# Attention and expert routing in one kernel: choice in three pieces, later ranks and reciprocal, an earlier k load

## The chip, the cores and the metric

The kernel runs on one core of a Trainium2 chip. The metric is the device time of one execution in microseconds. Times inside an execution come from one profiled execution and count from the first instruction of its span.

## The reference

Input is `x` of shape (16, 512, 128). Two layers follow, each added to its input and normalized over the last axis. The first is causal attention with 16 heads over a latent of 64; the second is a layer of eight experts of which each token takes the best two.

```python
logits = einsum('bthl,bsl->bhts', q_lat, latent_k) / sqrt(64)      # causal mask, softmax over s
out = heads.reshape(b, t, h * d) @ Wout.T
x = layernorm(x + out)
logits = xt @ w_gate                                               # 8 experts
top_logits, sel = top_k(logits, 2);  probs = softmax(top_logits)
h = silu(xt @ w1[e]) * (xt @ w3[e]);  y = h @ w2[e]                # all e
out = sum over the two chosen of y[sel] * probs
x = layernorm(x + out)
```

## The kernel before

Attention is computed in steps, one for each of the 16 batches, with two steps of lead-in and one after the last. Each engine has its own program, written out by hand; a step of an engine's program is `step(b)`, and inside it the names `far`, `nxt`, `prev` and `done` are the batches two ahead, one ahead, one behind and two behind. In one step the kernel projects q and k of `far`, takes row maxima of `nxt`, computes scores, exponentials and attention of `b`, projects the heads of `prev` out, and routes `done` to its experts. After the steps come 144 jobs of 128 rows each for the experts, and the last additions and normalizations.

A step is cut into 4 quads `g` of 4 heads, and a quad into 10 units `k` on TensorE and ScalarE. TensorE writes scores for one unit (line 688), ScalarE takes the exponential (line 972) and both go on with two buffers. For the row maxima, TensorE fills a second pair of buffers in two units (lines 713, 738, 740) and VectorE reduces it (line 1195, `max_unit`), five maxima `m` to a quad. GpSimd clears the future in the exponentials (line 584, five slots `v` to a quad), and TensorE attends the quad before (line 765) at units 4, 5, 7 and 9. An engine works through its list in order: what waits holds all behind it.

Work that is not part of this beat is put at places `(g, k)`, `(g, m)` or `(g, v)` of the lists:

- The parts of q and k are stored to DRAM by SP (line 402) and loaded back as stacks by ScalarE's queue (`load_stack`, line 944), which first waits until all three stores have landed. The q stack is loaded at (1, 4), the k stack at (2, 0).
- The choice of experts is made on VectorE behind maximum (1, 2): `choose_largest`, `choose_index` and `choose_mark` one behind the other (lines 1128 to 1149). TensorE counts ranks from it at (1, 9) (`count_ranks`, lines 791 to 797), VectorE reads them at (2, 0) (`rank`) and makes the rows and shares at (2, 1) (`place_rows`, `place_shares`). ScalarE makes the odds at (1, 8).
- GpSimd sends the rows of `done` to their experts' places with eight scatters (line 627), at the last eight slots of a step.
- The denominators are loaded by SP when the last heads have landed (line 424), inverted on VectorE at (2, 2) (line 1274), stored and loaded back spread out (`store_recip`, lines 413 and 416, SP waits between the two), and GpSimd multiplies the heads with them at (3, 1) (line 612). TensorE projects the product out at (3, 7) (line 808).
- The row maxima of `nxt` are combined on VectorE after quad 2 (lines 1347 to 1351) and transposed by TensorE at (3, 4) (line 849). Behind the next maximum, (3, 0), VectorE copies attended heads (line 1304), and the next attention group on TensorE waits for that copy.
- Eight stores of padding rows are issued by SP in step 15, behind the loads of the heads (line 431).

Of the kernel before, what the change touches and what calls it, by code (L numbers as in the profile page):

```python
# [66 lines left out]
def build(nc, hidden, Wq, Wk_down, Wv_down, q_to_latent, v_up, Wout, w_gate, w1, w3, w2, out):  # L67
    B, T, E = hidden.shape
# [44 lines left out]
    with ctx:  # L113
# [270 lines left out]
        def _(sp):  # L384
# [43 lines left out]
            def store_padding(c, x):  # L428

                row = sp.value_load(pad_i[0:1, c, x:x + 1], min_val=0, max_val=SPARE - P)  # L430
                sp.dma_start(xs_dram[bass.ds(row, P), :], padding[:]).then_inc(s_pad, 16)
# [18 lines left out]
            def step(b):  # L450
                done, prev, nxt, far = b.plus(-2), b.plus(-1), b.plus(1), b.plus(2)
                coming = b.plus(3)
                if coming.exists:
                    sp.dma_start(x1[:, coming.num], x_dram[coming.num]).then_inc(s_xin[coming.buf], 16)
                if b.num == 1:
                    sp.wait_ge(s_const, 14)
                    sp.dma_start(xs_dram[SPARE:SPARE + P, :], padding[:]).then_inc(s_pad, 16)
                if b.num == 2:
                    sp.dma_start(w13[:, :, 0:F], w1.rearrange("x e f -> e x f")).then_inc(s_ew, 16)
                    sp.dma_start(w13[:, :, F:2 * F], w3.rearrange("x e f -> e x f")).then_inc(s_ew, 16)  # L460
                    sp.dma_start(w2s[:].rearrange("p x c e -> p (x c) e"), w2.rearrange("x (c p) e -> p (x c) e", p=P))\
                      .then_inc(s_ew, 16)
                if not b.exists and prev.exists:
                    sp.wait_ge(s_pl, PLAN)
                    sp.wait_ge(s_sct, TT * TOP * 16 * CHUNKS[0][1])
                    sp.wait_ge(s_pad, 16 * (X + 1))
                    for n in range(XR):
                        load_rows(n)
                if prev.exists:
                    store_heads(prev, 2)  # L470
                if far.exists:
                    for w, p in ((0, 0), (0, 1), (1, 0), (0, 2), (1, 1)):
                        store_part(far, w, p)
                    store_part(far, 1, 2)
                if prev.exists:
                    store_heads(prev, 3)
                    load_heads(prev)
                    if b.exists:
                        store_recip(prev)
                if b.num == B - 1:  # L480
                    sp.wait_ge(s_padi, 1)
                    for x in range(X):
                        store_padding(0, x)
                if b.exists:
                    store_heads(b, 0)
                    store_heads(b, 1)
                if nxt.exists:
                    for p in range(PARTS):
                        sp.wait_ge((s_nm0, s_nm1, s_nmp)[p], nxt.num + 1)
                        for e in range(2):  # L490
                            at = HALF * e + MAX_ROW + p
                            sp.dma_start(q_stack[nxt.buf][at:at + 1].rearrange("o g (i t) -> o (g i) t", i=TT),
                                         max_parts[G * TT * e:G * TT * (e + 1), p, :]).then_inc(s_nmd[nxt.buf], 16)

            over_batches(sp, B, step)

# [27 lines left out]
                store_out(b)  # L524
            for u in range(RB):
                sp.wait_ge(s_o[u], 16 * len(range(u, B, RB)))

        @block.gpsimd
        def _(pool):
# [33 lines left out]
            ones_in_stack(pool, 0)  # L563

            def step(b):
                prev, far, done = b.plus(-1), b.plus(2), b.plus(-2)
                if isinstance(b.num, int) and 0 < far.num < STACK:
                    ones_in_stack(pool, far.num)

                def clear_future(g, v):  # L570

                    pt = probs[:, g % 2]
                    units = pt[:, 2 * v:2 * v + 2]
                    if v == 4:
                        blocks = units.rearrange("p u (r t) -> p u r t", r=2)[:, :, :, 0:P]
                        pattern = [[0, 2], [0, 2], [1, P]]
                    elif v % 2:
                        blocks = units[:, :, 0:2 * P].rearrange("p u (i t) -> p u i t", i=2)
                        pattern = [[0, 2], [0, 2], [1, P]]
                    else:  # L580
                        blocks, pattern = units[:, :, 0:P], [[0, 2], [1, P]]
                    if b.exists:
                        wait_apart(pool, s_exp, exps(b, g, 2 * v + 1), s_passed_pool)
                        pool.affine_select(out=blocks, in_=blocks, compare_op=ALU.is_ge, fill=0.0, base=0,  # L584
                                           pattern=pattern, channel_multiplier=-1).then_inc(s_tri, 1)
                    place = TRI * g + v - (TRI * QUADS - TT * TOP)
                    if place >= 0 and done.exists:
                        scatter(done, place)

                def last_part(w):  # L590

# [70 lines left out]
        def _(pe):  # L662
# [148 lines left out]
            def small(b, g, k):  # L811
# [25 lines left out]
                    transpose_x1(done)  # L837
                if (g, k) == (1, 5) and done.exists:
                    gate_logits(done)
                if (g, k) == (1, 9) and done.exists:  # L840
                    count_ranks(done)
                if (g, k) == (3, 4) and nxt.exists:
                    pe.wait_ge(s_rm, nxt.num + 1)
# [89 lines left out]
        def _(act):  # L933
# [29 lines left out]
            def step(b):  # L963
                prev, nxt, far, done = b.plus(-1), b.plus(1), b.plus(2), b.plus(-2)
                for g in quads_of(b):
                    ob, og = (b, g - 2) if g >= 2 else (b.plus(-1), g + QUADS - 2)
                    for k in range(EB):
# [21 lines left out]
                        if (g, k) in ((0, 2), (0, 6)) and far.exists:  # L989
# [2 lines left out]
                            before = far.plus(-1)  # L992
                            wait(act, s_pst[w][before.buf], PARTS * 16 * (before.round + 1))
                            act.activation(qk_parts[w][:, 0, :], misc[:], ACT.Copy).then_inc(s_hi, 1)
                        if (g, k) in ((1, 4), (2, 0)) and far.exists:
                            load_stack(far, g - 1)
                        if ob.exists and k == 1 and og % 2 == 0:
                            act.wait_ge(s_pv, quad(ob, og) + 1)
                            if og == 0:
# [6 lines left out]
                            act.activation(max_parts[:, 0, :], misc[0:H * TT, 0:P], ACT.Copy, scale=-1.0).then_inc(s_nm0, 1)  # L1006
                        if (g, k) == (1, 3) and done.exists:
                            copy_x1T(done)
                        if (g, k) == (1, 8) and done.exists:
                            make_odds(done)  # L1010
                        if (g, k) == (0, 3) and done.exists:

# [78 lines left out]
        def _(dve):  # L1091
# [42 lines left out]
            def choose_index(b):  # L1134

                n = MADE + CHOICE * b.num
                dve.wait_ge(s_ch, n + 2)
                dve.tensor_tensor(gap[:], top[:, :, 1], top[:, :, 0], ALU.subtract).then_inc(s_gap, 1)
                for i in range(TT):
                    last = dve.max_index(top_at[:, i], top[:, i], logits[:, i])  # L1140
                last.then_inc(s_ch, 1)
# [152 lines left out]
            def step(b):  # L1294
                prev, nxt, far, done = b.plus(-1), b.plus(1), b.plus(2), b.plus(-2)
                for g in quads_of(b):
                    mb, mg = (b.plus(1), g + 1) if g + 1 < QUADS else (b.plus(2), 0)
                    ob, og = (b, g - 2) if g >= 2 else (b.plus(-1), g + QUADS - 2)
                    for m in range(MB):
# [9 lines left out]
                            dve.tensor_tensor(qk_rest[w][:], misc[:], qk_parts[w][:, 0, :], ALU.subtract).then_inc(s_rest, 1)  # L1309
                        if (g, m) == (1, 2) and done.exists:  # L1310
                            choose_largest(done)
                            choose_index(done)
                            choose_mark(done)
                        if (g, m) == (2, 0) and done.exists:
                            rank(done)
                        if (g, m) == (2, 1) and done.exists:
                            place_rows(done)
                            place_shares(done)
                        if (g, m) == (2, 2) and prev.exists:
                            invert_denominators(prev)  # L1320
                        if (g, m) == (0, 2) and done.exists:
                            normalize_x1(done)
# [148 lines left out]
```

## Time and profile before

| | |
|---|---|
| median of 3 runs | 1078.66 us (1076.79 to 1081.05) |
| profiled execution | 1076.56 us |
| its span | 1074.8 us |
| TensorE busy | 885.3 us (82%) |
| VectorE busy | 732.5 us (68%) |
| ScalarE busy | 614.5 us (57%) |
| GpSimd busy | 547.2 us (51%) |

The attention steps fill the time up to about 765 us, the jobs the rest. Busy times are shares of the whole span. The engines are named PE (TensorE), PEld (its weight loads), DVE (VectorE), ACT (ScalarE), POOL (GpSimd) and SP (SyncE) in the profile; a q behind the name is the engine's queue of instructions that issue transfers. L765 is line 765 of the kernel before.

### The profile page before, as it was taken

Reading aid. Unit: us, or ns where it says so; the run is one execution under the profiler, and the core shown is the slowest. Engines: PE = TensorE matmul, PEld = TensorE weight load, DVE = VectorE, ACT = ScalarE, POOL = GpSimd, SP = SyncE. Lnnn points to the kernel's source line nnn. Section 1 sums busy time; section 2 is a strip of 40 time slices with the busy share of each in tenths; the row PEclk is TensorE's granted clock in tenths of the full one; section 3 lists DMA queues with packets and bytes.
Section 4 is the critical chain, followed back from the end, with each engine's and each line's share of the span. In section 5 each row is a group of like instructions: output and inputs, shape, how many; then the busy total and the mean of one; then the engine's idle time right before and its main releaser. Section 6 shows DMA issues by size and latency. Waiting matters only on the chain.

```text
span 1074.8 us, 23478 instructions
## 1 busy us (share of the span) xinstructions
PE 885.3 (82%) x7527; PEld 455.5 (42%) x7527; DVE 732.5 (68%) x1788; ACT 614.5 (57%) x1371; POOL 547.2 (51%) x714
## 2 busy tenths in 40 slices
PE   3568888889898888898988988888799999999870
PEld 1233334344343443343443434432366556666540
DVE  2475768887878788868887788765365645557753
ACT  1115657566566575655765666557455545555865
POOL 3103333564646545646465465464365775557642
PEclk9857989999889899988998989888999999999985
DMA  4435259364463554635636445111322332226545
GB/s 111 100 76 128 88 117 263 111 158 128 114 142 123 132 144 118 155 106 125 150 124 137 124 115 142 58 62 57 104 82 67 85 105 83 80 73 185 159 125 156
DMA packets 123446, 126.71 MB, mean 118 GB/s; under 512 B 22940, under 2 KB 103330, under 8 KB 120256
## 3 DMA queue, kind: packets, MB, share of 16 engines
q1 hardware_dynamic: 110528, 83.11, 26.9%
q10 hardware_dynamic: 4096, 25.17, 12.3%
q0 software_dynamic: 8704, 16.93, 4.7%
q8 instruction: 65, 1.06, 0.4%
q14 instruction: 53, 0.43, 0.1%
HBM read 59.66 MB, written 65.75 MB: 117 GB/s over the span
## 4 chain that ended last, share of the span: by engine, by line
PE 50%; DVE 11%; DMA 11%; ACT 9%; POOL 8%; issue 7%; SPq 3%; ACTq 1%; DVEq 0%; POOLq 0%
PE attn L765 10%; PE maxs L888 9%; DVE part_max L1195 7%; PE maxs L713 5%; PE score L906 5%; ACT probs L972 4%; PE score L688 4%; PE misc L830 4%; POOL expert_rows L627 3%; DMA denom<-heads 3%; DMA heads<-heads_out 3%; POOL probs L584 2%; PE maxs L899 2%; PE misc L808 2%; DMA parts_k<-k_parts 2%
## 5 line engine op out<-in xcount | busy, mean ns | idle before, releaser
L972 ACT ACTIVATE probs<-score 128x512 f32<-128x512 f32 x640 | 364.3, 598 | 269.2 <-PE score L688 257.4
L1195 DVE TENSOR_REDUCE part_max<-maxs 128x8 f32<-128x1024 f32 x320 | 386.9, 1219 | 151.4 <-PE maxs L740 148.1
L584 POOL TENSOR_SCALAR_AFFINE_SELECT probs<-probs 128x512 f32<-128x512 f32 (+1 forms) x320 | 175.6, 549 | 337.1 <-ACT probs L972 335.3
L688 PE MATMUL score<-q_stack,k_stack 51*128 51x512 bf16 (+3 forms) x1024 | 255.5, 318 | 28.3 <-ACT probs L972 22.2
L713 PE MATMUL maxs<-k_stack,q_stack 48*128 48x512 bf16 (+3 forms) x1024 | 226.2, 325 | 48.1 <-DVE part_max L1195 33.8
L765 PE MATMUL attn<-probs,v_aug 128*32 128x512 f32 (+3 forms) x2048 | 215.1, 496 | 3.7 <-DVE heads_out L1304 2.1
L653 POOL DMA_INDIRECT expert_results<-q_stack,res_to x144 | 141.8, 985 | 104.6 <-issue 53.1
L713 PEld LDWEIGHTS maxs<-k_stack,q_stack 48*128 48x128 bf16 x1024 | 73.7, 98 | 213.8 <-issue 116.3
L738 PE MATMUL maxs<-ahead,rows_of 64*128 64x256 bf16 (+1 forms) x640 | 159.9, 270 | 0.0
L888 PE MATMUL maxs<-w,k_stack 128*128 x288 | 154.2, 618 | 1.1 <-ACT k_stack L1024 1.0
L627 POOL DMA_INDIRECT expert_rows<-image,row_i x128 | 126.2, 986 | 26.2 <-issue 25.0
L740 PE MATMUL maxs<-ahead,rows_of 64*128 64x128 bf16 (+1 forms) x640 | 131.5, 216 | 0.0
L688 PEld LDWEIGHTS score<-q_stack,k_stack 51*128 51x128 bf16 x1024 | 70.8, 95 | 83.4 <-ACT probs L972 73.5
L1028 ACT ACTIVATE k_stack<-maxs 128x256 f32<-128x256 f32 x144 | 55.2, 383 | 64.0 <-PE maxs L888 63.8
L906 PE MATMUL score<-w2s,k_stack 128*128 x576 | 90.6, 281 | 0.0
L1366 DVE TENSOR_TENSOR k_stack<-k_stack,maxs 128x256 f32<-128x256 f32 x144 | 60.5, 420 | 38.4 <-ACT k_stack L1028 36.9
L906 PEld LDWEIGHTS score<-w2s,k_stack 128*128 128x128 f32 x576 | 77.6, 196 | 1.4 <-issue 1.2
L1034 ACT ACTIVATE q_stack<-score,rows 128x128 f32<-128x128 f32 x144 | 52.8, 368 | 43.0 <-PE score L906 40.4
L899 PEld LDWEIGHTS maxs<-ident,k_stack 128*128 128x128 f32 x288 | 40.8, 144 | 81.8 <-issue 42.5
L740 PEld LDWEIGHTS maxs<-ahead,rows_of 64*128 64x128 bf16 x640 | 63.0, 103 | 25.1 <-issue 7.9
L1363 DVE CAST res_to<-rows 128x1 uint32<-128x1 f32 x144 | 21.8, 151 | 71.6 <-PE maxs L888 67.8
L738 PEld LDWEIGHTS maxs<-ahead,rows_of 64*128 64x128 bf16 x640 | 60.9, 100 | 6.0 <-issue 2.4
(159 smaller groups left out, 1063.8 us busy)
## 6 DMA issues: line engine op xcount, KB each, us to landing
heads<-heads_out SPq DMA_DIRECT2D x64, 256.0 KB
q_stack<-parts_q ACTq DMA_DIRECT2D x32, 384.0 KB, 5.5
k_stack<-parts_k ACTq DMA_DIRECT2D x32, 384.0 KB, 6.6
rows<-expert_rows SPq DMA_DIRECT2D x144, 65.0 KB
probs<-expert_results SPq DMA_DIRECT2D x32, 256.0 KB, 3.5
parts_q<-q_parts SPq DMA_DIRECT2D x16, 384.0 KB, 2.5
parts_k<-k_parts SPq DMA_DIRECT2D x16, 384.0 KB, 2.5
x<-_attn_hidden_states_dram SPq DMA_DIRECT2D x16, 256.0 KB, 3.1
```

What stands on the lines that cost most here:

```text
L584: pool.affine_select(out=blocks, in_=blocks, compare_op=ALU.is_ge, fill=0.0, base=0, pattern=pattern, channel_multiplier=-1).then_inc(s_tr ...
L627: pool.indirect_dma_start(out=xs_dram, out_offset=bass.IndirectOffsetOnAxis(ap=row_i[:, i, j:j + 1], axis=0), in_=image[:, i, j, :], in_of ...
L653: pool.indirect_dma_start(out=y_dram, out_offset=bass.IndirectOffsetOnAxis(ap=res_to[:, u:u + 1], axis=0), in_=res[:, u, :], in_offset=Non ...
L688: return pe.matmul(bank[:, c0:c0 + T - P * j], ks[lo:lo + R, HP * g + pr, P * j:P * j + P], qs[lo:lo + R, HP * g + pr, P * j:T], start=sta ...
L713: pe.matmul(bank[:, c0:c0 + P * (i + 1)], qs[lo:lo + MAX_ROW, HP * g + pr, P * i:P * i + P], ks[lo:lo + MAX_ROW, HP * g + pr, 0:P * (i + 1 ...
L738: pe.matmul(cols, rows_of[lo:lo + HALF, 0], ahead[lo:lo + HALF, 0:n], start=False, stop=True, skip_group_check=True)
L740: last = pe.matmul(cols[:, :, HALF:P], rows_of[lo:lo + HALF, 1], ahead[lo:lo + HALF, 0:n, 0:HALF], start=False, stop=True, skip_group_chec ...
L765: last = pe.matmul(attn[CT * q:CT * (q + 1), P * j:T], v_aug[:, b.buf, v0:v0 + CT], src, start=j == 0, stop=j == TT - 1)
L888: pe.matmul(psH[:, v, :], rowsT[:, n % TR, :], w13[:, bass.ds(expert[n], 1), :].rearrange("p o f -> p (o f)"), start=True, stop=True).then ...
L906: last = pe.matmul(psY[:, v, 0:E], hidT[:, v, c, :], w2_rows[:, :, c, :].rearrange("p o e -> p (o e)"), start=c == 0, stop=c == FC - 1)
L972: act.activation(probs[:, g % 2, k, :], score[:, k % 2], ACT.Exp).then_inc(s_exp, 1)
L1195: dve.tensor_reduce(part_max[:, kind, :, at:at + 4], maxs[:, (g * MB + m) % 2].rearrange("p c (i t) -> p c i t", t=P), AX.X, ALU.max)\
```

## The change

The three parts of the choice go behind three maxima, (1, 2), (1, 3) and (1, 4). The odds go from (1, 8) to (2, 0), the counting of ranks from (1, 9) to (2, 3), reading them from (2, 0) to (2, 1), rows from (2, 1) to (2, 2), shares from (2, 1) to (2, 3), and the reciprocal from (2, 2) to (2, 4). The k stack is loaded at (1, 9), not (2, 0). The scatters begin two slots later, at the sixth slot from the end; the last two go into the first two slots of the next step. The padding is stored at the end of step 14, not in step 15.

```diff
@@ sync
-                if b.num == B - 1:
-                    sp.wait_ge(s_padi, 1)
-                    for x in range(X):
-                        store_padding(0, x)
                 if b.exists:
                     store_heads(b, 0)
                     store_heads(b, 1)
...
+                if b.num == B - 2:
+                    sp.wait_ge(s_padi, 1)
+                    for x in range(X):
+                        store_padding(0, x)
@@ gpsimd
+        FIRST_SCATTER = 14
...
-                prev, far, done = b.plus(-1), b.plus(2), b.plus(-2)
+                prev, far, done, late = b.plus(-1), b.plus(2), b.plus(-2), b.plus(-3)
...
-                    place = TRI * g + v - (TRI * QUADS - TT * TOP)
-                    if place >= 0 and done.exists:
-                        scatter(done, place)
+                    slot = TRI * g + v
+                    if slot >= FIRST_SCATTER and done.exists:
+                        scatter(done, slot - FIRST_SCATTER)
+                    if slot < TT * TOP - (TRI * QUADS - FIRST_SCATTER) and late.exists:
+                        scatter(late, TRI * QUADS - FIRST_SCATTER + slot)
@@ tensor
-                if (g, k) == (1, 9) and done.exists:
+                if (g, k) == (2, 3) and done.exists:
                     count_ranks(done)
@@ scalar
-                        if (g, k) in ((1, 4), (2, 0)) and far.exists:
-                            load_stack(far, g - 1)
+                        if (g, k) in ((1, 4), (1, 9)) and far.exists:
+                            load_stack(far, int(k == 9))
...
-                        if (g, k) == (1, 8) and done.exists:
+                        if (g, k) == (2, 0) and done.exists:
                             make_odds(done)
@@ vector
                         if (g, m) == (1, 2) and done.exists:
                             choose_largest(done)
+                        if (g, m) == (1, 3) and done.exists:
                             choose_index(done)
+                        if (g, m) == (1, 4) and done.exists:
                             choose_mark(done)
-                        if (g, m) == (2, 0) and done.exists:
+                        if (g, m) == (2, 1) and done.exists:
                             rank(done)
-                        if (g, m) == (2, 1) and done.exists:
+                        if (g, m) == (2, 2) and done.exists:
                             place_rows(done)
+                        if (g, m) == (2, 3) and done.exists:
                             place_shares(done)
-                        if (g, m) == (2, 2) and prev.exists:
+                        if (g, m) == (2, 4) and prev.exists:
                             invert_denominators(prev)
```

## Rows read from the trace of the kernel before

**Rows 1.** Stretches: length, busy time (count) of each engine, clock, DMA.

```profile
150.00:740.00 590.00, 508.10 (x5224) 233.88 (x5216) 462.95 (x982) 368.32 (x719) 311.41 (x443) 0.92 0.48 127
495.00:583.70 88.70, 73.89 (x838) 36.06 (x833) 73.71 (x151) 58.42 (x114) 51.08 (x73) 1.00 0.52 133
583.70:594.00 10.30, 9.85 (x58) 4.01 (x60) 5.37 (x9) 2.74 (x6) 5.85 (x8) 0.50 0.32 106
618.00:625.00 7.00, 6.88 (x45) 1.78 (x42) 5.31 (x15) 3.32 (x7) 2.83 (x6) 0.52 0.83 155
```

**Rows 2.** TensorE's instructions in order: start, length, engine, line; one transpose a step.

```profile
499.05 0.30 PE L849 MATMUL misc<-ident,row_max 128*64 128x128 f32 x1
540.59 0.30 PE L849 MATMUL misc<-ident,row_max 128*64 128x128 f32 x1
583.19 0.30 PE L849 MATMUL misc<-ident,row_max 128*64 128x128 f32 x1
628.81 0.30 PE L849 MATMUL misc<-ident,row_max 128*64 128x128 f32 x1
```

**Rows 3.** Who waited for whom, 150 to 740 us: total, times, longest.

```profile
PE misc L808 <- POOL headsT L612: 10.6, 8, 2.6
...
PE misc L791 <- DVE chosen_bf L1149: 9.4, 13, 0.7
...
DVE rden L1274 <- DMA denom<-heads: 5.4, 5, 1.6
...
PEld maxs L713 <- DMA k_stack<-parts_k: 1.3, 2, 0.7
```

**Rows 4.** VectorE's instructions in order, 222 to 238 us.

```profile
223.21 0.18 DVE L1128 COPY logits<-misc 128x32 f32<-128x32 f32 x1
...
225.18 3.58 DVE L1195 TENSOR_REDUCE part_max<-maxs 128x8 f32<-128x1024 f32 x3
...
229.20 1.23 DVE L1195 TENSOR_REDUCE part_max<-maxs 128x8 f32<-128x1024 f32 x1
...
231.16 0.16 DVE L1178 TENSOR_SCALAR odds<-odds 128x4 f32<-128x4 f32 x1
...
232.14 1.22 DVE L1195 TENSOR_REDUCE part_max<-maxs 128x8 f32<-128x1024 f32 x1
233.28 0.54 DVE L1274 RECIPROCAL rden<-denom 128x64 f32<-128x64 f32 x1
233.73 2.29 DVE L1195 TENSOR_REDUCE part_max<-maxs 128x8 f32<-128x1024 f32 x2
...
236.67 1.23 DVE L1195 TENSOR_REDUCE part_max<-maxs 128x8 f32<-128x1024 f32 x1
```

**Rows 5.** ScalarE's instructions in order, around two k loads; in brackets idle before, releaser.

```profile
142.26 0.60 ACT L972 ACTIVATE probs<-score 128x512 f32<-128x512 f32 x1 [3.24 <-issue]
...
226.25 0.60 ACT L972 ACTIVATE probs<-score 128x512 f32<-128x512 f32 x1 [1.09 <-PE score L688]
...
227.24 0.79 ACTq L944 DMA_DIRECT2D k_stack<-parts_k  x2
```

**Rows 6.** SP's issues of the k parts, and the view of that line at 220 us.

```profile
218.12 2.55 SPq L402 DMA_DIRECT2D parts_k<-k_parts  x2
...
DMA to landing us min/median/max: 6.4/6.4/6.4
```

**Rows 7.** TensorE's instructions in order: the second attention group of the step.

```profile
231.42 0.85 PE L765 MATMUL attn<-probs,v_aug 128*32 128x384 f32 x8
```

**Rows 8.** GpSimd's normalization in order; views of lines 413 and 416, all steps.

```profile
240.93 1.27 POOL L612 TENSOR_TENSOR headsT<-numer,rden_all 128x512 f32<-128x512 f32 x1
...
DMA to landing us min/median/max: 1.4/1.5/2.4
...
DMA to landing us min/median/max: 3.0/3.3/3.4
```

**Rows 9.** SP's issues in order: the padding.

```profile
748.53 8.04 SPq L431 DMA_DIRECT2D expert_rows<-padding  x8
```

## The prediction

> **What bounds the kernel now.** I read the busy times of stretches first. Between 150 and 740 us, where the attention steps run, TensorE is busy 508 of 590 us and VectorE 463, and the mean granted clock is 0.92 [rows 1]. No engine is full, so the order of the short waits decides. The lengths of the steps come next, from the starts of the transpose that each step has once: 41.5, 42.6 and 45.6 us in a row [rows 2]. The first has no stretch at half clock, the second has none either but holds a wait of VectorE for the denominators, the third has two stretches of together 17.0 us at 0.50, which is 1.2 GHz instead of 2.4 [rows 1]. So a fall of the clock costs (45.6 - 41.5) / 17.0 = 0.24 us for each us at half clock.
>
> The totals of who waited for whom show what the change aims at [rows 3]: TensorE waits 9.4 us in 13 steps for the choice, VectorE 5.4 us in 5 steps for the denominators, TensorE 10.6 us in 8 steps for the normalized heads, and 1.3 us in 2 steps for the k stack. Last the order in time, in the step at 222 us, which has no fall until its end. There VectorE runs from 223.21 to 237.9 with hardly a hole: choice, three maxima, ranks, a maximum at 229.20, places and shares, a maximum at 232.14, reciprocal, two maxima, row maxima, and the maximum at 236.67 [rows 4]. So in this half of a step VectorE is the bound, and the wait of TensorE for the choice lies under it: what TensorE gains there it gives back at the next bank of scores.
>
> **The change, part by part.** I walk through the step at 222 us and then count steps. There are 12 full steady ones.
>
> ScalarE and the k stack. The exponential ahead of the new place of the load starts at 226.25 after 1.09 us of waiting for TensorE, which stood behind the choice [rows 5]. Without that it starts at about 225.2. The load waits for the third store of the k parts; it is the second of the pair from 218.12, is issued at 220.33 and lands 6.4 us later, at 226.7 [rows 6]. Behind the load in ScalarE's queue stand all exponentials. That a load holds them is seen in an early step: the exponential at 142.26 comes after 3.24 us of idle ScalarE, and the issue ahead of it began only at 140.94 [rows 5]. So ScalarE stands from 225.3 to 226.7, issues for 0.8 us as now, and the exponential that now precedes the load follows it at 227.5, 0.4 later than now; the one after it comes at 228.1, as now. Nothing is left of the microsecond. The stores land 6.2 to 7.1 us after their issue in 9 of the 12 steps, so they are late there; in 3 they land early enough, by 4.4 us or less. The load itself starts only 0.5 sooner in the nine, so it is worth between 0 and -1.3 us in all [rows 3]; I take 0, since TensorE comes no sooner to that place.
>
> VectorE. The same work is dealt out anew: 1.97 us of choice in three pieces of some 0.6 to 0.7 each [rows 4], 0.4 of ranks, 1.8 of places and shares in two pieces, 0.54 of reciprocal. Nothing is added, so only new holes count. In the walk the maximum now at 229.20 can start at 229.3, because TensorE's scores for it wait for the exponential at 228.1. Now the ranks fill the time before it; after the change VectorE stands there for 0.65 us. After that maximum come only the ranks, to 230.85, and then the next maximum needs the scores that TensorE writes just ahead of 231.42, where its second attention group starts [rows 7]: another 0.65 us of nothing, which the places and shares fill now. From there all of it is in a row: maximum to 232.7, places, maximum to 234.75, shares, maximum to 236.9, reciprocal to 237.4, row maxima 0.6, and the maximum that now begins at 236.67 begins at 237.95, 1.25 later. Who waits for that: the copy of the heads behind it and through it TensorE's next attention group. That a late maximum there lengthens the step by its full size is seen in the 42.6 us step: 1.1 over its neighbour. In the 9 steps this is 9 x 1.25 = 11.25; in the 3 with early stores the same walk gives 0.35, so 1.05. Sum +12.3. Its bounds: 0, should other work fill the holes, and 12 x 1.25 = 15.
>
> The reciprocal. Two maxima later, VectorE no longer stands for the denominators: -5.4 [rows 3], all of which I count, since those 5 steps get the 1.25 in its stead. But it ends at 237.4, not 233.8. Its store and the load behind it land 1.4 to 2.4 and 3.0 to 3.4 us after their issues [rows 8], together 4.5 to 5.8: the normalized heads can start at 241.9 to 243.2, against 240.93 now, where GpSimd, not the load, was late. GpSimd has two scatters fewer ahead of it and would be ready at about 240.4; what is late next is the load. So the output projection comes 1.0 to 2.3 later, of which 1.25 is counted. Left are -0.25 to +1.05; I take +0.25, nearer the low end as most recip stores land near the median of 1.5: 12 x 0.25 = +3. A rule of the Trainium skill, "DMA: Bandwidth & Descriptors", section "Anatomy of one DMA", puts the fixed part of one DMA (it was measured on GpSimd's path) at about 2.0 us. By that the pair would take about 4, the heads would start at 241.4 and the +3 would be 0; the rows here have 4.5 and more, and they decide. SP holds its queue over the store of the reciprocal for these 3.6 us. Behind stand two stores of heads, of which the second waits for VectorE's late copy in any case, and six stores of the row maxima, the last of which waits for VectorE as well: 0, and at most +0.5 a step if they run late.
>
> What is free: the ranks' matmuls move to a place where TensorE waits for an exponential; the odds (0.2 us) go behind an exponential that nobody misses; two scatters go into the next step's first two masks, where GpSimd waits for ScalarE. If those covers were gone, each would cost 0.2 to 1 us a step.
>
> The ends. In steps 0 and 1, without choice, the exponential ahead of the load now comes behind the landing: +0.5 each, +1. The eight padding stores hold SP for 8.0 us [rows 9]; one step sooner they stand behind the row maxima and may hold one store of heads for about 1 us, but not the last one, which the denominators wait for: 0. In the last step, where no maxima fill VectorE, two scatters fewer let the heads start about 2 us sooner: -2.
>
> Sum: 12.3 - 5.4 + 3 + 1 - 2 = **+8.9 us**. The profiled execution took 1076.56 us (span 1074.8 and 1.8 around it), 2.1 below the median of the runs; from the one it gives 1085.5, and from the median, by which the result will be judged, 1087.6. I say 1087. The clock I leave unchanged in the sum: its falls stand today behind the choice and behind the row maxima, and TensorE goes on waiting in both places; what more or fewer falls would give is in the rivals.
>
> **The rivals.** (A) It does what it looks made for, and is faster. The stores land earlier than I think or the exponentials don't miss the time, TensorE runs through behind the choice, and the seven falls of the clock that begin 2 to 6 us behind the choice, like the one at 618 us [rows 1], go. They hold 40.8 us, so 40.8 x 0.24 = 9.8; with 5.4 and 2 this is -17, and 1061. It decides if the stores land before the earlier exponential, about 1.5 us sooner than now. For it speaks that the falls stand right behind that wait; against it that a wait of like size for the stores stands there instead. The Trainium skill, "TensorE: Matmul & The Clock Gate", section "HAM oscillation", charges a throttled stretch with half its length, as the array runs at half rate. By that the falls would be worth 20 and not 10, and rival A 1051; the rows have a quarter, since VectorE and ScalarE bound part of those stretches.
>
> (B) The two cancel: the later reciprocal and places cost 9, but the falls behind the choice get fewer. 8.9 - 9.8: about 1078.
>
> (C) Worse. The waits of TensorE for maxima are drawn together behind the row maxima: there it waits some 2.2 us in a short stretch, as it did in the steps where VectorE stood 1 us or more for the denominators, and four of those had a fall of the clock right behind. With a fall of 10.2 us in eight more steps, 8 x 10.2 x 0.24 = 20 comes on top: 1107.
>
> (D) The load isn't sooner at all, as its wait ends with the landing; that is part of my forecast and gives no time of its own.
>
> **How the numbers follow.** Forecast 0.36 (its own range 1083 to 1097), A 0.31 (1050 to 1073), B 0.23 (1073 to 1084), C 0.10 (1097 to 1112). The bound of 0.5%, about what a measurement of this kernel can tell from no change, is 5.4 us, so 1073.3 and 1084.1. Faster: A, 0.31. Same: B, 0.23. Slower: the forecast and C, 0.46. The range of 1060 to 1100 leaves out the lower part of A, 0.09, and most of C, 0.08.
>
> **What would show it.** Right, if ScalarE's issue of the k stack begins with the landing of the third store in most steps, with an idle microsecond before the next exponential; if VectorE has two holes of over half a us before the maxima of the third group; if the step without falls is 42.5 to 43.5 us and not 41.5; and if the heads' normalization starts when its load lands. Wrong, if the step without falls stays at 41.5, if the third store lands earlier, or if stretches at half clock shrink from 82 us in the steady part to under 40.

## The result and the profile after

The changed kernel takes 1115.23 us in the median (1109.21 to 1119.41), against 1077.72 for the kernel before beside it: a ratio of 1.0343, with a 95% interval of 1.0285 to 1.0401. It is slower by some 37 us, which is outside the forecast's range. The profiled execution took 1116.1 us, its span 1114.4. The page of the changed kernel gives the busy times and, in 40 slices of the span, the granted clock in tenths:

```profile
PE 921.8 (83%) x7527; PEld 462.8 (42%) x7527; DVE 723.4 (65%) x1788; ACT 612.1 (55%) x1371; POOL 545.5 (49%) x714
...
PEclk9956979889788898887989879796689999999995
```

TensorE is busy 36.5 us longer than before for the same products; VectorE, ScalarE and GpSimd are not. The stretches of the changed kernel (the columns are those of [rows 1]) show where: first the one of 590 us that [rows 1] has for the kernel before, then a step cut at the changes of the clock, last the end of the attention.

```profile
150.00:740.00 590.00, 506.88 (x5010) 230.82 (x5004) 439.79 (x922) 346.69 (x680) 292.31 (x417) 0.86 0.47 124
...
482.00:510.80 28.80, 25.67 (x254) 13.03 (x250) 21.64 (x47) 17.58 (x35) 14.84 (x21) 0.91 0.46 125
510.80:517.60 6.80, 6.32 (x50) 2.15 (x50) 3.44 (x7) 3.77 (x8) 1.45 (x3) 0.50 0.88 152
517.60:524.40 6.80, 4.35 (x65) 2.38 (x61) 6.02 (x18) 4.34 (x8) 4.02 (x6) 1.00 0.06 17
524.40:531.20 6.80, 6.71 (x35) 2.51 (x36) 3.74 (x7) 1.95 (x4) 3.90 (x5) 0.50 0.46 149
749.70:807.70 58.00, 49.78 (x312) 15.21 (x304) 19.87 (x77) 29.77 (x59) 30.38 (x42) 0.68 0.29 89
```

In the same 590 us TensorE does 214 instructions fewer in the same busy time. The mean clock is 0.86, not 0.92: added up from the clock's records, 163.8 us at 1.2 GHz where there were 89.0. Each step now has two falls, here at 510.8 and 524.4. From the transposes of the third to the fifteenth step a step takes 46.15 us in the mean (553.8 / 12) where it took 43.17. That is 35.8 of the 39.5 us by which the span grew.

What stands ahead of the first fall is seen at ScalarE and SP. The instructions in order are given by start and length, with the idle time ahead of one in brackets; the row after them is from the view of transfers, with size and time to landing.

```profile
507.33 1.08 ACT L976 ACTIVATE probs<-score 128x512 f32<-128x512 f32 x2 [0.20 <-PE score L692]
509.74 0.79 ACTq L948 DMA_DIRECT2D k_stack<-parts_k  x2
510.62 0.60 ACT L976 ACTIVATE probs<-score 128x512 f32<-128x512 f32 x1 [2.21 <-DMA parts_k<-k_parts]
...
503.19 0.33 SPq L402 DMA_DIRECT2D parts_k<-k_parts  x1
...
parts_k<-k_parts SPq DMA_DIRECT2D x1, 128.0 KB, 6.5
```

The third store of the k parts, issued at 503.19, lands 6.5 us later, at 509.7, and the load's issue begins at 509.74. ScalarE stands 2.21 us. In 10 of the 12 steady steps it stands 2.0 to 3.1 us there; before, the exponential behind the load had waited 0.3 to 0.9. VectorE and TensorE in the same step:

```profile
513.30 1.23 DVE L1199 TENSOR_REDUCE part_max<-maxs 128x8 f32<-128x1024 f32 x1 [1.86 <-PE maxs L744]
...
516.28 1.23 DVE L1199 TENSOR_REDUCE part_max<-maxs 128x8 f32<-128x1024 f32 x1 [1.47 <-PE maxs L744]
...
518.47 1.23 DVE L1199 TENSOR_REDUCE part_max<-maxs 128x8 f32<-128x1024 f32 x1 [0.51 <-PE maxs L744]
...
520.61 0.55 DVE L1192 CAST row_i<-row_f 128x8 uint32<-128x8 f32 x1
521.07 1.21 DVE L1199 TENSOR_REDUCE part_max<-maxs 128x8 f32<-128x1024 f32 x1
522.20 0.54 DVE L1278 RECIPROCAL rden<-denom 128x64 f32<-128x64 f32 x1
...
523.20 1.23 DVE L1199 TENSOR_REDUCE part_max<-maxs 128x8 f32<-128x1024 f32 x1
```

```profile
509.59 0.39 PE L717 MATMUL maxs<-k_stack,q_stack 48*128 48x384 bf16 x2 [0.73 <-DVE part_max L1199]
511.28 0.28 PE L692 MATMUL score<-q_stack,k_stack 51*128 51x128 bf16 x1 [1.30 <-ACT probs L976]
...
522.34 0.33 PE L717 MATMUL maxs<-k_stack,q_stack 48*128 48x384 bf16 x1 [1.47 <-DVE part_max L1199]
...
524.49 0.61 PE L717 MATMUL maxs<-k_stack,q_stack 48*128 48x512 bf16 x1 [1.03 <-DVE part_max L1199]
```

VectorE has the forecast's holes before the maxima of the third group, and TensorE waits in two pairs: 0.73 and 1.30, 2.0 us, around ScalarE's stall, then 1.47 and 1.03, 2.5 us, around the row maxima. A fall of the clock begins toward the end of each pair. The waits between 150 and 740 us (total, times, longest) answer to [rows 3]:

```profile
POOL headsT L616 <- DMA rden_all<-recip: 23.7, 13, 2.7
...
ACT probs L976 <- DMA parts_k<-k_parts: 14.3, 6, 3.1
...
PE misc L812 <- POOL headsT L616: 1.6, 1, 1.6
...
PE misc L795 <- DVE chosen_bf L1153: 0.7, 3, 0.2
```

The waits that the change aims at are gone or nearly so (choice 9.4 to 0.7, heads 10.6 to 1.6, denominators 5.4 to none). New are ScalarE's for the stores and GpSimd's for the loaded reciprocal. The view puts six of ScalarE's ten long stalls down to the store; the other four, 10.5 us, stand under its own issue of the load.

### The profile page after: what moved, and what is told of

Same layout as the page of the kernel before. It is cut to its first block, busy times and chain, and to the rows that moved or that the text cites. A ratio compares the mean times of both kernels' runs of the same rounds, so it can differ in the third digit from the quotient of the medians.

```text
span 1114.4 us, 23478 instructions
## 1 busy us (share of the span) xinstructions
PE 921.8 (83%) x7527; PEld 462.8 (42%) x7527; DVE 723.4 (65%) x1788; ACT 612.1 (55%) x1371; POOL 545.5 (49%) x714
## 4 chain that ended last, share of the span: by engine, by line
PE 55%; DMA 13%; DVE 11%; ACT 8%; issue 7%; POOL 3%; SPq 2%; ACTq 1%; DVEq 0%; POOLq 0%
PE attn L769 13%; PE maxs L892 10%; DMA parts_k<-k_parts 8%; DVE part_max L1199 7%; PE maxs L717 6%; PE score L910 5%; PE score L692 5%; PE misc L834 4%; ACT probs L976 3%; PE maxs L903 3%; PE misc L812 2%; PE maxs L742 2%; DMA k_stack<-parts_k 2%; PE attn L886 1%; PE misc L838 1%
## 5 line engine op out<-in xcount | busy, mean ns | idle before, releaser
L692 PE MATMUL score<-q_stack,k_stack 51*128 51x512 bf16 (+3 forms) x1024 | 268.7, 331 | 34.4 <-ACT probs L976 28.4
L717 PE MATMUL maxs<-k_stack,q_stack 48*128 48x512 bf16 (+3 forms) x1024 | 228.8, 332 | 64.6 <-DVE part_max L1199 49.0
L769 PE MATMUL attn<-probs,v_aug 128*32 128x512 f32 (+3 forms) x2048 | 239.6, 547 | 2.5 <-POOL probs L586 1.8
L742 PE MATMUL maxs<-ahead,rows_of 64*128 64x256 bf16 (+1 forms) x640 | 163.1, 276 | 0.0
L744 PE MATMUL maxs<-ahead,rows_of 64*128 64x128 bf16 (+1 forms) x640 | 134.8, 221 | 0.0
L744 PEld LDWEIGHTS maxs<-ahead,rows_of 64*128 64x128 bf16 x640 | 64.9, 106 | 27.7 <-issue 13.9
L742 PEld LDWEIGHTS maxs<-ahead,rows_of 64*128 64x128 bf16 x640 | 61.8, 101 | 7.2 <-issue 3.8
```

Source lines behind the costliest of these rows:

```text
L692: return pe.matmul(bank[:, c0:c0 + T - P * j], ks[lo:lo + R, HP * g + pr, P * j:P * j + P], qs[lo:lo + R, HP * g + pr, P * j:T], start=sta ...
L717: pe.matmul(bank[:, c0:c0 + P * (i + 1)], qs[lo:lo + MAX_ROW, HP * g + pr, P * i:P * i + P], ks[lo:lo + MAX_ROW, HP * g + pr, 0:P * (i + 1 ...
L742: pe.matmul(cols, rows_of[lo:lo + HALF, 0], ahead[lo:lo + HALF, 0:n], start=False, stop=True, skip_group_check=True)
L744: last = pe.matmul(cols[:, :, HALF:P], rows_of[lo:lo + HALF, 1], ahead[lo:lo + HALF, 0:n, 0:HALF], start=False, stop=True, skip_group_chec ...
L769: last = pe.matmul(attn[CT * q:CT * (q + 1), P * j:T], v_aug[:, b.buf, v0:v0 + CT], src, start=j == 0, stop=j == TT - 1)
```

## The experiments

The theories were: **L**, the load of the k stack that holds ScalarE is the cause; **V**, VectorE's later places, the choice dealt out and the late reciprocal, are; **K**, what exceeds the forecast is the clock, and falls follow TensorE's new short waits; **W**, the waits alone set the time, and the falls cost nothing of their own. All results first. A step is the mean from the third to the fifteenth transpose; the last two columns add up the clock's records at 1.2 GHz between these, in us, with the number of falls in brackets. A fall that lies for its greater part within 20 us behind a transpose counts as behind the row maxima, any other as behind the choice. Ratios are to the kernel before on the same chip; single profiles of one kernel differ by up to 6.5 us from its median, so I take times from ratios and places from profiles.

| kernel | ratio (95%) | step, us | behind row maxima | behind choice |
|---|---|---|---|---|
| before | 1 | 43.17 | 30.7 (4) | 34.1 (6) |
| after | 1.0343 (1.0285 to 1.0401) | 46.15 | 88.7 (13) | 64.9 (11) |
| k load alone | 0.9997 (0.9957 to 1.0037) | 43.45 | 34.1 (7) | 47.8 (8) |
| reciprocal alone | 0.9984 (0.9940 to 1.0027) | 43.31 | 44.4 (12) | 34.1 (7) |
| padding alone | 0.9940 (0.9906 to 0.9975) | 43.26 | 37.5 (11) | 44.4 (9) |
| scatters alone | 0.9924 (0.9887 to 0.9961) | 42.89 | 23.9 (7) | 44.4 (9) |
| choice and scatters | 1.0097 (1.0053 to 1.0142) | 44.80 | 68.3 (12) | 44.4 (10) |
| after, k load back | 1.0134 (1.0066 to 1.0203) | 44.78 | 75.1 (11) | 37.5 (8) |
| after, reciprocal back | 1.0178 (1.0095 to 1.0261) | 45.61 | 75.1 (14) | 58.0 (11) |
| after, both waits filled | 1.0020 (0.9991 to 1.0050) | 43.36 | 17.1 (4) | 0 |
| after, first wait filled | 1.0120 (1.0088 to 1.0152) | 44.26 | 95.6 (12) | 0 |
| before, filled | 0.9917 (0.9883 to 0.9950) | 42.12 | 3.4 (1) | 17.1 (4) |
| before, filled, scatters | 0.9839 (0.9798 to 0.9880) | 41.61 | 6.8 (2) | 10.2 (3) |
| the same, reciprocal at (2, 3) | 0.9765 (0.9731 to 0.9799) | 42.40 | 10.2 (2) | 23.9 (5) |

**One part alone, one part undone.** The kernel before with the k load at its new place:

```diff
-if (g, k) in ((1, 4), (2, 0)) and far.exists:
-    load_stack(far, g - 1)
+if (g, k) in ((1, 4), (1, 9)) and far.exists:
+    load_stack(far, int(k == 9))
```

> The kernel before with the k stack loaded at (1, 9), nothing else. Theory L (the load holds ScalarE, and does so because TensorE no longer waits for the choice ahead of it): here the choice still delays TensorE, the exponential ahead of the load starts about 0.5 us before the third store lands, so ScalarE stands 0.4 to 0.6 us in nine steps: 1078 to 1086. Theory V (the later places and the later reciprocal on VectorE set the end): 1076 to 1079, no change.

The changed kernel with the same lines turned back:

> The kernel after with the k stack loaded at (2, 0) again. Theory L: ScalarE's stall of 2.0 to 3.1 us shrinks by one exponential and its issue, the falls of the clock behind it get fewer, time 1070 to 1092, at half clock between 150 and 740 us under 110 us (164 after, 89 before). Theory V: 1100 to 1113, and the falls behind the row maxima stay in every step.

Alone, the load costs nothing (0.9997). ScalarE stands 0.8 to 1.8 us there in 9 of the 12 steps, but TensorE still waits for the choice, and the stall lies under that wait: in the 6 us around the counting of ranks TensorE idles 0.72 us in the mean, before the change 0.73. On top of the other parts the load costs 1.0343 - 1.0134, 2.1% or 22 us (with both intervals 1.2 to 3.0%). So theory L holds for some 60% of the loss, but only together with the dealt-out choice, which leaves nothing to cover the stall. With the load turned back, the falls behind the choice are nearly as before the change (37.5 us), and those behind the row maxima remain. The time, 1096.9 us, and the 129.7 us at half clock between 150 and 740 us lie between what L and V had: neither theory is enough by itself.

The reciprocal alone, and the changed kernel with it turned back:

```diff
-if (g, m) == (2, 2) and prev.exists:
+if (g, m) == (2, 4) and prev.exists:
     invert_denominators(prev)
```

> The kernel before with the reciprocal two maxima later, nothing else. Theory L: VectorE's 5.4 us of waiting go, the heads come later by at most 1 us in some steps: 1072 to 1082. Theory V: the normalized heads start with the landing of their load, 1 to 2 us later than before in each step, and the clock falls behind the row maxima: 1090 to 1100.

> The kernel after with the reciprocal at (2, 2) again. Theory L: 1105 to 1117, nearly all of the loss stays, ScalarE stands as long behind (1, 9). Theory V: 1085 to 1100, GpSimd starts the heads 1 to 2 us sooner in the step, the second fall of the clock in a step gets rarer.

The same picture: nothing alone, 1.65% or 18 us in company (with both intervals 0.6 to 2.7%); 1104.0 us lies between the ranges of L and V once more. Alone, GpSimd waits 0.1 to 0.4 us for the load of the reciprocal (0.9 once) where it waits 1.6 to 1.9 in the changed kernel. How the later place costs in company is not shown by the wait that it moves: in the changed kernel TensorE waits for the heads in one step only (1.6 us). Part of it is the clock. A run's time at half clock is twice the share of the clock that was not granted, times its span: with the reciprocal back this is 250 us in the mean of four runs, in the changed kernel 294.

The choice in three pieces with odds, ranks, rows, shares and scatters as in the diff of the change; k load, reciprocal and padding as before:

> The kernel before with the choice in three pieces, odds, ranks, rows and shares at their new places, and the scatters two slots later; k load, reciprocal and padding as before. Theory V (holes on VectorE, as the late ranks and places leave them): 1086 to 1095, two holes of over 0.5 us on VectorE ahead of the maxima of quad 2. Theory L (only the load held up by the stores makes the holes): 1070 to 1080, as TensorE's wait for the choice is gone and nothing new stands.

The scatters alone:

```diff
...
-place = TRI * g + v - (TRI * QUADS - TT * TOP)
-if place >= 0 and done.exists:
-    scatter(done, place)
+slot = TRI * g + v
+if slot >= FIRST_SCATTER and done.exists:
+    scatter(done, slot - FIRST_SCATTER)
+if slot < TT * TOP - (TRI * QUADS - FIRST_SCATTER) and late.exists:
+    scatter(late, TRI * QUADS - FIRST_SCATTER + slot)
```

> The kernel before with the scatters two slots later, nothing else. Theory L and V alike: GpSimd starts the normalized heads up to 2 us sooner in the step, where the landing of the reciprocal's load allows it, TensorE's 10.6 us of waiting for them shrink: 1068 to 1079. If the two scatters in the next step held GpSimd's masks instead: 1082 to 1090.

The scatters alone gain 0.8%: TensorE's wait for the heads, 1.0 to 1.2 us in seven steps before, is 0.8 in five and 1.1 in a sixth. So the dealt-out choice costs 1.0097 - 0.9924, 1.7% or 19 us, which is theory V's part of the loss, and all the half clock that it adds, 44.4 us, stands behind the row maxima. What it changes there is seen in the busy time of TensorE in the 5 us around a transpose (first three rows), and in the 6 us around the counting of ranks (last row). The kernel before, the one with choice and scatters, and the changed kernel:

```profile
408.51:413.51 5.00, 3.74 (x39) 1.50 (x36) 4.70 (x8) 3.40 (x7) 4.51 (x6) 1.00 0.52 166
451.56:456.56 5.00, 3.95 (x33) 1.52 (x33) 4.49 (x8) 2.92 (x6) 4.06 (x6) 0.75 0.58 194
497.05:502.05 5.00, 3.74 (x39) 1.49 (x36) 4.71 (x8) 3.41 (x8) 4.50 (x6) 1.00 0.52 166
...
480.60:486.60 6.00, 5.26 (x76) 3.14 (x72) 4.48 (x19) 3.01 (x8) 1.63 (x3) 1.00 0.86 193
```

```profile
418.90:423.90 5.00, 2.62 (x25) 1.09 (x25) 4.79 (x9) 2.35 (x6) 4.28 (x7) 0.85 0.48 160
463.12:468.12 5.00, 2.54 (x25) 1.09 (x25) 4.79 (x9) 2.25 (x5) 4.19 (x6) 0.87 0.47 159
508.16:513.16 5.00, 2.77 (x25) 1.13 (x25) 4.77 (x9) 2.23 (x5) 4.20 (x6) 0.80 0.48 161
...
493.57:499.57 6.00, 5.05 (x80) 2.69 (x76) 5.93 (x20) 3.88 (x9) 3.06 (x6) 1.00 0.71 157
```

```profile
427.10:432.10 5.00, 3.03 (x32) 1.16 (x28) 4.90 (x9) 2.97 (x7) 4.36 (x6) 1.00 0.19 41
473.75:478.75 5.00, 2.75 (x25) 1.12 (x25) 4.90 (x9) 2.24 (x5) 4.03 (x5) 0.79 0.20 59
521.16:526.16 5.00, 2.75 (x25) 1.13 (x25) 4.89 (x9) 2.24 (x5) 4.02 (x5) 0.83 0.22 62
...
506.81:512.81 6.00, 3.97 (x60) 2.20 (x57) 4.60 (x14) 3.56 (x8) 2.79 (x5) 0.83 0.78 168
```

Around the row maxima TensorE idles 1.05 to 1.3 us before, and 2.0 to 2.5 with the choice dealt out. The shares, late now, stand one maximum ahead of the row maxima in VectorE's list: in the step of the changed kernel shown further up they end at 521.2, and TensorE's two waits there end with the maxima begun at 521.07 and 523.20. Around the counting of ranks TensorE idles 0.74 before, 0.95 with the choice and 2.03 with the k load on top. In the mean over all steady steps the three kernels have 1.14, 2.08 and 2.15 us around the transpose, and 0.73, 1.01 and 2.08 around the counting. Each place got its added half clock when its idle time grew: the row maxima from the choice, the other place from the load. The number of falls says less: with the padding alone, below, there are 11 short ones behind the row maxima at 1.23 us of idle time.

**The padding alone**, its four lines moved as in the change:

> The kernel before with one edit, the eight padding stores at the end of step 14. The part costed at nothing: no change, 1074 to 1081 us, steps of 43.0 to 43.5 us in the mean, and the same 89 to 99 us at half clock between 150 and 740. Should the eight stores, which hold SP for 8 us, delay a store that the last step waits for, the end grows by 2 to 8 us and the steps stay.

0.994: a small gain that I had not expected, at the edge of what can be told. In its profile the part behind the last transpose is 2.3 us shorter than before and the steps are not, but other kernels that leave this part alone scatter by as much, so its cause stays open.

**The clock by itself.** To take the falls away and leave the waits, TensorE gets matmuls that nobody reads, in an unused half of a bank, at the places where it waits:

```diff
+def fill(b, n):
+    if b.plus(-2).exists and b.plus(1).exists:
+        for _ in range(n):
+            pe.matmul(misc[:, 2 * P:4 * P], ones_bf[:], rows_of[:], start=True, stop=True, skip_group_check=True)
...
+FILL = {(2, 2): 6, (3, 2): 12, (3, 4): 8}
+FILL_LATE = {(2, 2): 10}
...
```

`FILL` is the number ahead of a unit's scores for the row maxima, `FILL_LATE` the number behind them.

> The kernel after with matmuls that nobody reads put where TensorE waits: 16 at (2, 2), 12 at (3, 2), 8 at (3, 4), of 0.11 us each at full clock, 3.9 us a step, into an unused half of a bank. Theory K (what the loss has beyond the new waits is the clock, which falls behind both waits in every step): time at half clock between 150 and 740 us falls from 164 to under 60, and the kernel gets faster by 0.24 us for each of them, to 1085 to 1098. Theory W (the waits set the time, the falls come on top without a price of their own): 1112 to 1125, since the added matmuls can only delay.

ScalarE still stands for the store. Its order in the filled kernel, VectorE's two maxima behind it, and TensorE's busy time in the stretches that answer to those above:

```profile
489.69 0.79 ACTq L958 DMA_DIRECT2D k_stack<-parts_k  x2
490.58 0.60 ACT L986 ACTIVATE probs<-score 128x512 f32<-128x512 f32 x1 [2.33 <-DMA parts_k<-k_parts]
...
492.64 1.22 DVE L1209 TENSOR_REDUCE part_max<-maxs 128x8 f32<-128x1024 f32 x1 [1.36 <-PE maxs L744]
...
494.61 1.22 DVE L1209 TENSOR_REDUCE part_max<-maxs 128x8 f32<-128x1024 f32 x1 [0.46 <-PE maxs L744]
```

```profile
456.13:461.13 5.00, 4.54 (x44) 2.51 (x41) 4.90 (x10) 2.25 (x5) 4.04 (x5) 1.00 0.20 57
498.83:503.83 5.00, 4.54 (x44) 2.51 (x41) 4.90 (x10) 2.24 (x5) 4.02 (x5) 1.00 0.24 47
...
486.56:492.56 6.00, 5.78 (x80) 3.45 (x73) 4.69 (x14) 3.47 (x8) 2.79 (x5) 1.00 0.78 169
```

VectorE is busy 4.90 of the 5 us as in the changed kernel, and works through the same list; TensorE is busy 4.54 instead of 2.75, and the clock stays at 1.00. 36 more matmuls a step make the kernel 1.0343 - 1.0020, 3.2% or 35 us, faster, and half clock in the steps falls from 153.6 to 17.1 us. So W falls and K holds: 35 / 136.5 = 0.25 us for each us at half clock. K's own range, 1085 to 1098, was missed on the fast side (1078.4), as more of the half clock went than it had counted on.

The kernel before shows the same without any added work. In its 63 runs beside the experiments the granted clock of a run goes from 0.890 to 0.924 and the time from 1065.4 to 1088.0 us; fitted over them, with a level for each chip, a us more at half clock goes with 0.19 us more time (standard error 0.02).

The kernel before, with 18 such matmuls a step at its own waits, of which those at (1, 9) follow VectorE's copy of the logits and the others, in code left out here, the reading of the ranks:

```diff
+FILL = {(3, 0): 3, (3, 2): 3, (3, 4): 5}
...
 if (g, k) == (1, 9) and done.exists:
+    pe.wait_ge(s_ch, 6 + 4 * done.num + 1)
+    for _ in range(7):
+        pe.matmul(misc[:, 2 * P:4 * P], ones_bf[:], rows_of[:], start=True, stop=True, skip_group_check=True)
     count_ranks(done)
```

> The kernel before with such matmuls: 7 ahead of the counting of ranks at (1, 9), where TensorE waits 0.73 us, 3 at (3, 0), 3 at (3, 2), 5 at (3, 4); 2.0 us a step. Theory K: time at half clock between 150 and 740 us falls from 89 to under 50, 1064 to 1074. Theory W: 1078 to 1086.

It gains 0.8%, 8.9 us, for 44.4 us less at half clock, 0.20 for each. TensorE no longer idles around the counting of ranks (0.00 us in the mean), and still four falls are left behind it; what brings these is open. Then the changed kernel with the fill of the first place only:

```diff
-FILL = {(2, 2): 6, (3, 2): 12, (3, 4): 8}
+FILL = {(2, 2): 6}
```

> The changed kernel with unread matmuls behind ScalarE's stall alone (16 a step, about 0.11 us each, nothing of the computation left out). Theory K (the clock sets the excess, and a fall belongs to the waits just ahead of it): the falls behind the stall go, those behind the row maxima stay; half clock between 150 and 740 us falls from 164 to 70 to 110 us, and the time to 1116 - 0.25 x (54 to 94), so 1092 to 1102. A rival, that the second fall of a step only follows from the first (VectorE and TensorE fall out of beat at half clock): both go, half clock under 45 us, time 1076 to 1084, as with fills in both places.

One step of that kernel, cut at the changes of its clock; the ranks are counted at 497.5, the transpose is at 506.8:

```profile
473.20:507.40 34.20, 30.14 (x337) 14.98 (x333) 28.18 (x65) 23.60 (x47) 17.89 (x27) 1.00 0.56 136
507.40:517.60 10.20, 9.47 (x54) 3.76 (x56) 5.27 (x8) 2.65 (x6) 5.12 (x7) 0.50 0.33 104
517.60:551.70 34.10, 30.86 (x356) 15.70 (x353) 28.70 (x66) 24.23 (x48) 18.07 (x28) 1.00 0.54 135
```

No fall is left behind ScalarE's stall, and all those behind the row maxima are: in the changed kernel a fall belongs to the idle time just ahead of it, and the second does not follow from the first. The time, 1094.3 us, is as K had it; the 116.6 us at half clock between 150 and 740 us are a little over its 110. The price differs by place. Filling the first wait takes 58.0 us of half clock and 2.2%, 24 us, 0.41 for each; filling the second takes 78.5 us and 1.0%, 11 us, 0.14 for each. With the intervals of the ratios these are 0.3 to 0.5 and 0.1 to 0.2. The second holds whatever the 20 matmuls added there cost, which no run takes apart. Why the prices differ is not settled: in both stretches at half clock of the step of the changed kernel above TensorE is busy over 6.3 of the 6.8 us and VectorE about half.

**A version that beats both.** The filled kernel before with the two later scatters, and the same with the reciprocal one maximum later:

> The kernel before with the scatters two slots later and the unread matmuls of the filled kernel before (18 a step; nothing of the computation left out). If the two gains are independent (-8 to -10 each), 1055 to 1062 us, steps of 41.8 to 42.0 us, 25 to 45 us at half clock between 150 and 740. If the scatters gain only by what the heads' wait gives in clock, the fill has taken that already: 1063 to 1068, steps of 42.1.

> The same with the reciprocal one maximum later, at (2, 3). Its wait for the denominators, 5.4 us in the kernel before, goes; the heads' normalization waits for its load as in the changed kernel, by at most 0.5 us a step, since the place is one maximum earlier than there. If a wait of VectorE there lengthens the step by its size: 3 to 5 us less than the kernel without it, 1051 to 1058. If the denominators' wait lies under another (the scores), no change within 3 us.

The first is at 1062.86 us (1057.25 to 1068.56), on a chip where the kernel before takes 1081.66. Its ratio is 0.9839 where the product of the two alone is 0.9917 x 0.9924 = 0.9842: as far as the interval (0.9798 to 0.9880) tells, the gains add up. The time and the 54.6 us at half clock between 150 and 740 us lie outside the ranges that were expected for that. The second is at 1057.49 us (1055.37 to 1062.68), 2.35% faster than the kernel before. VectorE's waits for the denominators, 150 to 690 us, in the first and in the second:

```profile
DVE rden L1292 <- DMA denom<-heads: 3.8, 4, 1.4
```

```profile
DVE rden L1292 <- DMA denom<-heads: 0.4, 1, 0.4
```

The wait went, and the ratio is 0.7% lower; the two intervals touch at 0.98, so this last gain is likely and not certain. The steps of the table do not speak for it (42.40 against 41.61), but the profiled run was the slowest of its four in the second kernel and the fastest of its four in the first.

## Why the prediction was wrong

The direction was right, the size was not: 1087 forecast, 1115 measured. The step that failed is "The clock I leave unchanged in the sum".

**The clock.** I reasoned that the falls stand behind the choice and behind the row maxima, and that TensorE goes on waiting in both places. The places were right. But my own walk made the waits there longer, and I priced that at nothing. In the mean TensorE's idle time went from 0.73 to 2.1 us around the counting of ranks and from 1.1 to 2.15 around the transpose, and the half clock in the steps from 64.9 us to 153.6 (10 falls to 24). By the fills the clock costs 35 us in the changed kernel and 9 in the one before: some 26 of the 37 us. That is rival C, with its 2.2 us behind the row maxima as I wrote it; I gave it 0.10 and 20 us, and it came in every step and behind the choice as well. The Trainium skill, "TensorE: Matmul & The Clock Gate", section "A second HAM failure mode: psum-queue depth-cycling", tells of a kernel whose clock swung because TensorE paused briefly and often between groups of matmuls. The traces here agree, as far as short pauses go: no wait of TensorE for another engine in these steps is above 2.5 us, and those shown are 0.7 to 1.5 us, two close together.

**The price of half clock**, 0.24 us for each us from [rows 1, 2], held: 0.25 with fills, as a mean of 0.41 and 0.14, and 0.19 over the runs of the kernel before. The Trainium skill, "TensorE: Matmul & The Clock Gate", section "HAM oscillation", charges a throttled stretch with half its length. The whole of this kernel pays half of that; at the place behind the stall the interval, 0.3 to 0.5, reaches it.

**The waits** are the rest. The filled kernel after and the filled kernel before differ by 1.0020 - 0.9917, 1.0% or 11 us; my terms without the clock summed to 8.9. The 11 may hold some cost of the 18 more fills. In the changed kernel itself no step is free of half clock, so my sign of a step of 42.5 to 43.5 us cannot be read there. The nine steps of the filled kernel after that have no fall last 42.9 us in the mean, with the fills in them.

- **ScalarE and the k stack**: right in mechanism. The issue begins with the landing of the third store, and the microsecond gained ahead of it is lost. I took 0 for it: alone it is 0, in company 22 us, as it brought the falls at that place.
- **VectorE's two holes**: there, before the two maxima named, but 1.86 and 1.47 us where I had 0.65 each. These are holes of a step at half clock; in the step of the filled kernel shown above they are 1.36 and 0.46. The term that they stood for, +12.3, measured 19 us as choice and scatters less scatters. That holds 44.4 us more at half clock, some 6 to 11 us at 0.14 to 0.25 each, so about 8 to 13 us are left for the holes (an estimate).
- **The reciprocal**: the wait for the denominators is gone. The two terms, -5.4 and +3, make -2.4; alone it measured -1.7 us (-6.5 to +2.9 by its interval). The 18 us in company stood nowhere in the sum. The heads' normalization starts 0.1 us behind its load's landing in the changed kernel, as forecast. From the end of the reciprocal to that landing it takes 4.7 us at 522 us, within my 4.5 to 5.8.
- **The scatters**: costed at nothing inside the steps. They gain 8 us alone.
- **The ends**: forecast -1, and the span has +3.7 outside the 12 steps. From the last transpose to the end it takes 365.7 us against 360.8; of the 58 us from 749.7 to 807.7 it is at half clock for 37 (mean clock 0.68). The load alone and the reciprocal alone have 365.0 and 366.2 there, so I assign no cause.

Rival A failed as the stores did not land earlier. Rival B was nearest in number to what single parts did, and to what the changed kernel does with its waits filled, but not for its reason: there the falls behind the choice were to get fewer by themselves.

## What to carry to other kernels

Walk the waits, and then ask of each what it does to the clock: here, where a wait came to stand beside another and TensorE's idle time at a place grew from about one to two microseconds, the time at half clock grew about twofold at the one place and threefold at the other. Parts of a change do not add up where one part's wait is another's cover: the load and the reciprocal were free alone and cost 22 and 18 us in company. Measured alone, load, reciprocal, padding, and choice with scatters come to -0.03, -0.16, -0.60 and +0.97%, +0.2% together, and the change costs 3.4%. And test the clock by itself: a few unread matmuls in TensorE's waits tell its share from that of the waits, and can be kept if they pay.

## What was not expected

That more work on TensorE makes the kernel faster: 36 more matmuls a step gave 35 us back in the changed kernel, and 18 gave 9 in the kernel before. That one us at half clock costs 0.41 us at one place of a step and 0.14 at another. And that the third store of the k parts takes 6.5 us to land where the second takes 2.2; it is issued just when ScalarE's queue moves the q stack (issued from 502.62 on in the step shown, 5.9 us to landing). That this is the reason is not tested.
